# Linear attention per 128-row tile, the GpSimd masks moved, and the two layers reordered

## The chip, the cores and the metric

One Trainium2 chip, all 8 of its cores, one batch element on each. The metric is the device time in microseconds of the slowest core.

## The reference, cut to what matters

Each core has x of 256 rows by 128 channels. A causal linear attention (16 heads of 8 channels, 64 features a head) is normalised and added; then come two layers of windowed attention (8 heads of 64, window 64, a block sees itself and the block before) with a gated MLP, normalised and added.

```python
def _features(x, omega, quad_nodes, quad_weights):
    xn = x / jnp.maximum(jnp.linalg.norm(x, axis=-1, keepdims=True), 1e-12)
    proj = jnp.einsum('bhtd,rhdm->rbhtm', xn, omega)
    arg = jnp.clip(proj * sqrt_2s - s, -20.0, 20.0)
    feat = jnp.exp(arg) / np.sqrt(M) * jnp.sqrt(jnp.maximum(quad_weights, 0.0))
    ...
# causal: kv_cur and k_cur are running sums over t
ctx = jnp.einsum('bhtf,bhtfd->bhtd', q_ch, kv_cur)
den = jnp.maximum(jnp.einsum('bhtf,bhtf->bht', q_ch, k_cur), 1e-06)
out = (ctx / den) @ Wout + bout

def _layer(x, ...):
    q, k, v = jnp.split(shift_token(x) @ wqkv, 3, axis=-1)
    q, k = rotary_xpos(l2norm(q) * qs, l2norm(k) * ksc)
    x = x + local_attention(q, k, v) @ wo
    h = layernorm(shift_token(x)) * lg + lb
    a, g = jnp.split(h @ w1 + b1, 2, axis=-1)
    return x + (a * jax.nn.gelu(g)) @ w2 + b2

x = x + _layernorm(_L0_attn_ref(_layernorm(x), ...))
x = x + _layernorm(_L0_ffn_ref(_layernorm(x), ...))   # _layer twice
```

## The kernel before

The 256 rows are two tiles of 128 (u = 0, 1), and the five engines each run one hand-ordered list, tied by semaphores. The linear attention goes in four steps of four heads, each over both tiles: features on TensorE, exp on ScalarE, clip on VectorE, scores on TensorE, the causal mask (half of it by VectorE straight from PSUM, half by a ScalarE copy and a GpSimd multiply), and sums on TensorE. Tile 0's sums close with the last step, and only then come its division, projection and two norms, while TensorE finishes tile 1. The variance's eps and its power -0.5 are GpSimd's. In each layer the two tiles go through the same chain half a phase apart, and the order of the calls on each engine decides who waits. Matmuls of zeros (`idle`) fill some of TensorE's waits.

Of the kernel before, what the change touches and what calls it, by code (L numbers as in the profile page):

```python
# [113 lines left out]
def build(nc, x_in, first_in, feat_in, attn_in, rot_in, b_in, c_in, out):  # L114
    with ExitStack() as ctx:
# [7 lines left out]
        def pack_tile(pack, name):  # L123
# [41 lines left out]
        a_exp = sb("a_exp", [P, 2, 2, 2 * SEQ])  # L165
        a_f = sb("a_f", [P, 2, 2, 2 * SEQ])
        a_S = sb("a_S", [P, 2, 2, 2, SEQ + P])
# [39 lines left out]
            x_var x_rstd xn_ready xnT_ps xnT_sb aqk_ps av_ps aqk_sb asq_sb av_sb ass_ps  # L207
            ass_sb aln_sb arn_sb aqkn_sb feat_ps feat_exp feat_clip aS_ps aS_out aS_masked0 aS_masked1 aS_masked_last sums_ps ao_ps den_floored
# [10 lines left out]
         x_var, x_rstd, xn_ready, xnT_ps, xnT_sb, aqk_ps, av_ps, aqk_sb, asq_sb, av_sb, ass_ps,  # L219
         ass_sb, aln_sb, arn_sb, aqkn_sb, feat_ps, feat_exp, feat_clip, aS_ps, aS_out, aS_masked0, aS_masked1, aS_masked_last, sums_ps, ao_ps, den_floored,  # L220
# [10 lines left out]

        var_ready = [sem(f"var_ready{u}") for u in range(UPS)]
# [16 lines left out]
        feat_home = [cols((0, 1, 6, 7, 0, 1, 0, 1)[h], 0, BANK) for h in range(2 * STEPS_A)]  # L249
        aS_home = [ps[:, 2:4], ps[:, 4:6]]  # L250
        num_home, den_home = [cols(6 + u, 0, P) for u in tiles], [cols(6 + u, P, P) for u in tiles]
        y_home = [cols(0, 0, CH), cols(6, 0, CH)]
# [35 lines left out]
        def _(pool):  # L288
# [51 lines left out]
            def scores_masked(s):  # L340
                pool.wait_ge(aS_out, s + 1)
                if s == 0:
                    pool.wait_ge(attn_loaded, 16)
                diagonal = a_S[:, s % 2, 1].rearrange("p h (a t) -> p h a t", t=P)[:, :, 0:3:2]
                G.tensor_tensor(diagonal, diagonal,  # L345
                                attn["causal"][:, 0:P].unsqueeze(1).unsqueeze(1).broadcast_to([P, 2, 2, P]),
                                ALU.mult).then_inc(aS_masked1, 1)

            for s in range(STEPS_A - 1):
                scores_masked(s)  # L350

            def own_masked():
                pool.wait_ge(aS_out, STEPS_A)
                own = a_S[:, (STEPS_A - 1) % 2, 0, :, 2 * P:]
                G.tensor_tensor(own, own, attn["causal"][:, 0:P].unsqueeze(1).broadcast_to([P, 2, P]),
                                ALU.mult).then_inc(aS_masked1, 1)
# [30 lines left out]
            own_masked()  # L387
            inverse_root(0, LN_Y)
            inverse_root(0, LN_X1)
            inverse_root(1, LN_Y)  # L390
            inverse_root(1, LN_X1)
            keys_summed(0, 0)
            queries_summed(0, 0)
            values_gathered(0, 0)
            keys_summed(0, 1)
            queries_summed(0, 1)
# [7 lines left out]
            values_gathered(1, 0)  # L404
            keys_summed(1, 1)
            queries_summed(1, 1)
# [8 lines left out]
        def _(act):  # L415
# [30 lines left out]
            def features_exp(h):  # L446
                act.wait_ge(feat_ps, h + 1)
                if h == 0:
                    act.wait_ge(feat_ready, 3)
                    act.wait_ge(quad_root, 1)  # L450
                if h >= 4:
                    act.wait_ge(feat_clip, h - 3)
                A.activation(a_exp[:, h // 2 % 2, h % 2], feat_home[h], ACT.Exp,  # L453
                             bias=quad[:, 5:6], scale=quad[:, 1:2]).then_inc(feat_exp, 1)

            def scores_out(s):

                act.wait_ge(aS_ps, 2 * s + 2)
                if s >= 2:
                    act.wait_ge(ao_ps, s - 1)  # L460
                copy(a_S[:, s % 2, 1], aS_home[1][:, :, 0:3 * P]).then_inc(aS_out, 1)

            for h in range(4):
                features_exp(h)
            for s in range(STEPS_A - 2):
                scores_out(s)
                features_exp(2 * s + 4)
                features_exp(2 * s + 5)
            scores_out(STEPS_A - 2)

            def rest_out():
                act.wait_ge(aS_ps, 2 * STEPS_A + 1)
                copy(a_S[:, (STEPS_A - 1) % 2, 0, :, P:], aS_home[0][:, :, P:3 * P]).then_inc(aS_out, 1)
# [70 lines left out]
            rest_out()  # L544
            act.wait_ge(ones_ready, 2)
            hidden_low(0, 0)
            squares(0, 0, 1)
# [3 lines left out]
            values(0, 0)  # L551
            squares(0, 1, 1)
            values(0, 1)
            norms_inverted(0, 0, 1)
            squares(0, 1, 0)
            queries_turned(0, 0)
            keys_turned(0, 0)
            norms_inverted(0, 0, 0)
            norms_inverted(0, 1, 1)
            weights_exp(0, 0, 0)  # L560
            queries_turned(0, 1)
            keys_turned(0, 1)
            norms_inverted(0, 1, 0)
            weights_exp(0, 0, 1)
            weights_exp(0, 1, 0)
            out_turned(0, 0, 0)
            weights_exp(0, 1, 1)
# [15 lines left out]
            A.preload_act_table_set("natural_log_exp_and_others")  # L583
            squares(1, 0, 0)
            hidden_high(1)
            hidden_low(1, 1)
            squares(1, 1, 1)
# [3 lines left out]
            norms_inverted(1, 0, 0)  # L591
            queries_turned(1, 0)
            keys_turned(1, 0)
            values(1, 1)
            norms_inverted(1, 1, 1)
            weights_exp(1, 0, 0)
            queries_turned(1, 1)
            keys_turned(1, 1)
            norms_inverted(1, 1, 0)
            weights_exp(1, 0, 1)  # L600
            weights_exp(1, 1, 0)
            out_turned(1, 0, 0)
            weights_exp(1, 1, 1)
# [14 lines left out]
        def _(dve):  # L618
# [11 lines left out]
            def stats(t, u):  # L630

                V.bn_stats(st6[:, u, 0:6], t)
                dve.drain()
                V.bn_aggr(st2[:, u], st6[:, u, 0:6]).then_inc(var_ready[u], 1)  # L634
# [11 lines left out]
            last.then_inc(x_var, 1)  # L646
# [36 lines left out]
            def features_clip(h):  # L683
                dve.wait_ge(feat_exp, h + 1)
                if h == 0:
                    dve.wait_ge(prep_dve, 1)
                if h >= 4:
                    dve.wait_ge(aS_ps, h - 3)
                V.tensor_scalar(a_f[:, h // 2 % 2, h % 2], a_exp[:, h // 2 % 2, h % 2], quad[:, 6:7], quad[:, 7:8],  # L689
                                ALU.max, ALU.min).then_inc(feat_clip, 1)  # L690

            def scores_masked(s):

                dve.wait_ge(aS_ps, 2 * s + 1)
                if s >= 2:
                    dve.wait_ge(ao_ps, s - 1)
                mult(a_S[:, s % 2, 0], aS_home[0][:, :, 0:3 * P],
                     attn["causal"].unsqueeze(1).broadcast_to([P, 2, 3 * P])).then_inc(aS_masked0, 1)

            last_S = a_S[:, (STEPS_A - 1) % 2]  # L700

            def diagonal_masked(r):

                dve.wait_ge(aS_ps, 2 * (STEPS_A - 1) + r + 1)
                dve.wait_ge(ao_ps, STEPS_A - 2)
                mult(last_S[:, r, :, 0:P], aS_home[r][:, :, 0:P],
                     attn["causal"][:, 0:P].unsqueeze(1).broadcast_to([P, 2, P])).then_inc(aS_masked_last, 1)

            def rest_masked():

                dve.wait_ge(aS_ps, 2 * STEPS_A + 2)
                mult(last_S[:, 1, :, P:], aS_home[1][:, :, P:3 * P],
                     attn["causal"][:, P:].unsqueeze(1).broadcast_to([P, 2, 2 * P])).then_inc(aS_masked_last, 1)

            features_clip(0)
            features_clip(1)
            dve.wait_ge(attn_loaded, 16)
            for s in range(STEPS_A - 1):
                scores_masked(s)
                features_clip(2 * s + 2)  # L720
                features_clip(2 * s + 3)
                if s == 1:
                    dve.wait_ge(rot_loaded, 16)
                    V.tensor_copy(masks[:], rot["masks"].rearrange("p (u k) -> p u k", u=UPS).unsqueeze(2).broadcast_to(
                        [P, UPS, HP, KEYS])).then_inc(masks_ready, 1)
                    V.tensor_copy(ident_bf[:], ident).then_inc(masks_ready, 1)
            for r in range(2):
                diagonal_masked(r)
# [740 lines left out]
```

## Time and profile before

| | |
|---|---|
| median of 3 | 104.74 us |
| lowest and highest | 104.7 and 113.37 us |
| the profiled execution's own time | 105.1 us |
| its span, slowest core (all cores) | 103.3 us (102.5 to 103.3) |
| granted TensorE clock, by core | 0.987 to 1.000 |
| busy: PE, DVE, ACT, POOL | 88%, 67%, 53%, 37% |
| chain that ended last: PE, issue, ACT, DVE, DMA, POOL | 44%, 15%, 11%, 8%, 8%, 7% |

PE's busy time includes the matmuls of zeros (17.4 us of them, line 1020). The chain is the row of work, followed back from the last instruction, in which each piece released the next; "issue" in it is time in which an engine waited for nothing that the profile shows.

### The profile page before, as it was taken

The numbers are of one execution on the slowest core, as the hardware profiler recorded it, in microseconds if no ns is written. First come the engines' busy times: TensorE is split into PE (matmuls) and PEld (weight loads), VectorE is DVE, ScalarE is ACT, GpSimd is POOL, SyncE is SP. The second block draws the span as 40 slices with busy tenths as digits, with TensorE's granted clock in tenths as the row PEclk, the third lists the DMA queues.
The fourth block names the chain that finished last, engine by engine and source line by source line (L and its number), as shares of the span: only waits on it lengthen the run. The fifth ranks groups of instructions, "written<-read, shape, count | busy, mean of one in ns | idle before, by whom it ended". The sixth has DMA issues, their size and how long they took to land.

```text
span 103.3 us, 2148 instructions; the slowest of 8 cores (102.5 to 103.3 us)
## 1 busy us (share of the span) xinstructions
PE 90.9 (88%) x790; PEld 60.8 (59%) x790; DVE 69.4 (67%) x192; ACT 54.7 (53%) x127; POOL 37.7 (37%) x70
## 2 busy tenths in 40 slices
PE   5967996999999789979899999998998899999930
PEld 2315535669786234365688867943565779867820
DVE  1223746798387659999675576479889675577661
ACT  3113628838020037758976835475976976935500
POOL 6033994550522524776000034005766000133220
PEclk9999999999999999999999999999999999999999
DMA  0969999400000000000000000000000000000000
GB/s 16 285 169 327 285 347 298 162 6 0 6 0 3 0 6 0 3 0 3 0 0 0 6 0 0 0 0 0 6 0 3 0 0 0 6 0 0 0 25 25
DMA packets 1594, 5.14 MB, mean 50 GB/s; under 512 B 176, under 2 KB 688, under 8 KB 1328
## 3 DMA queue, kind: packets, MB, share of 16 engines
q1 hardware_dynamic: 1296, 4.57, 14.9%
q10 hardware_dynamic: 288, 0.44, 1.7%
q8 instruction: 6, 0.10, 0.4%
q14 instruction: 4, 0.03, 0.1%
HBM read 4.88 MB, written 0.13 MB: 48 GB/s over the span
## 4 chain that ended last, share of the span: by engine, by line
PE 44%; issue 15%; ACT 11%; DVE 8%; DMA 8%; POOL 7%; POOLq 3%; ACTq 0%; DVEq 0%
DMA feat_sb<-feat_in 8%; PE ps L1198 6%; PE ps L1061 6%; PE ps L1161 5%; PE ps L1226 5%; POOL rstd L303 5%; PE ps L1108 4%; PE ps L1020 4%; PE ps L1055 3%; ACT b_p L514 3%; PE ps L1207 3%; POOLq L302 2%; POOL xb L385 2%; ACT b_sq L488 2%; ACT b_qT L419 2%
## 5 line engine op out<-in xcount | busy, mean ns | idle before, releaser
L1020 PE MATMUL ps<-zeros 128*128 128x512 bf16 x60 | 17.4, 411 | 1.2 <-DVE zeros L636 1.2
L514 ACT ACTIVATE b_p<-ps,b_nb,b_rnn 128x128 f32<-128x128 f32 x32 | 12.0, 454 | 3.0 <-DVE b_nb L622 3.0
L1161 PE MATMUL ps<-b_sb,hT 128*128 128x512 f32 x24 | 11.9, 606 | 0.8 <-ACT hT L419 0.4
L1020 PEld LDWEIGHTS ps<-zeros 128*128 128x128 bf16 x60 | 6.3, 110 | 7.2 <-issue 2.6
L385 POOL TENSOR_TENSOR xb<-xa,c_sb 128x128 f32<-128x128 f32 x4 | 1.8, 454 | 22.4 <-DVE xa L625 22.4
L1198 PE MATMUL ps<-b_kT,b_qT 64*64 64x128 f32 (+1 forms) x96 | 7.8, 278 | 1.3 <-ACT b_kT L419 1.3
L360 POOL TENSOR_TENSOR b_ra<-b_ra,b_rb 128x512 f32<-128x512 f32 x4 | 5.1, 1270 | 9.4 <-DVE b_rb L622 9.3
L1061 PEld LDWEIGHTS ps<-a_f 64*128 64x128 f32 x72 | 5.4, 187 | 4.3 <-DVE a_f L689 3.1
L1198 PEld LDWEIGHTS ps<-b_kT,b_qT 64*64 64x64 f32 (+1 forms) x96 | 6.4, 151 | 2.4 <-ACT b_kT L419 2.3
L453 ACT ACTIVATE a_exp<-ps,quad 128x512 f32<-128x512 f32 x8 | 5.7, 774 | 3.9 <-PE ps L1055 3.9
L1061 PE MATMUL ps<-a_f 64*128 64x128 f32 (+1 forms) x72 | 6.6, 321 | 1.3 <-DVE a_f L689 1.3
L301 POOL TENSOR_TENSOR st<-st,eps_col 128x1 f32<-128x1 f32 (+1 forms) x11 | 2.1, 190 | 15.0 <-DVE st L634 8.6
L814 DVE TENSOR_REDUCE b_mx<-ps 128x4 f32<-128x512 f32 x8 | 5.5, 688 | 2.6 <-PE ps L1198 2.5
L1226 PE MATMUL ps<-b_v,b_pT 128*128 128x65 f32 (+1 forms) x64 | 7.1, 254 | 0.0
L488 ACT ACTIVATE b_sq<-ps 128x512 f32<-128x512 f32 x8 | 4.8, 596 | 4.1 <-PE ps L1161 4.1
L303 POOL TENSOR_TENSOR rstd<-st,pow_cols 128x1 f32<-128x1 f32 (+1 forms) x11 | 6.3, 570 | 1.6
L1226 PEld LDWEIGHTS ps<-b_v,b_pT 128*128 128x128 f32 (+1 forms) x64 | 6.0, 164 | 1.2 <-DVE b_pT L829 0.9
L1161 PEld LDWEIGHTS ps<-b_sb,hT 128*128 128x128 f32 x24 | 4.1, 195 | 4.4 <-issue 2.5
L345 POOL TENSOR_TENSOR a_S<-a_S,attn_sb 128x512 f32<-128x512 f32 x3 | 4.4, 1479 | 6.1 <-ACT a_S L419 6.1
L1270 PE MATMUL ps<-c_hT,c_sb 128*128 128x128 f32 (+1 forms) x48 | 6.4, 281 | 0.0
L795 DVE TENSOR_REDUCE b_ss<-b_sq 128x8 f32<-128x512 f32 x8 | 5.3, 678 | 1.1 <-ACT b_sq L488 1.1
L622 DVE TENSOR_TENSOR a_S<-ps,attn_sb 128x768 f32<-128x768 f32 (+2 forms) x6 | 4.3, 733 | 2.3 <-PE ps L1061 2.3
(133 smaller groups left out, 202.5 us busy)
## 6 DMA issues: line engine op xcount, KB each, us to landing
b_sb<-b_in SPq DMA_DIRECT2D x2, 1024.0 KB, 13.6
c_sb<-c_in SPq DMA_DIRECT2D x2, 601.0 KB, 14.9
rot_sb<-rot_in SPq DMA_DIRECT2D x1, 512.0 KB, 8.7
attn_sb<-attn_in SPq DMA_DIRECT2D x1, 448.0 KB, 7.7
first_sb<-first_in ACTq DMA_DIRECT2D x1, 256.0 KB, 3.6
feat_sb<-feat_in ACTq DMA_DIRECT2D x1, 170.0 KB, 7.9
x<-x_in SPq DMA_DIRECT2D x1, 128.0 KB, 3.4
result<-f_y SPq DMA_DIRECT2D x2, 64.0 KB, 1.6
```

The source lines that it names most:

```text
L303: return G.tensor_tensor(rstd[:, u:u + width], var, pow_cols[:, 1:2].broadcast_to([P, width]), ALU.pow)
L453: A.activation(a_exp[:, h // 2 % 2, h % 2], feat_home[h], ACT.Exp, bias=quad[:, 5:6], scale=quad[:, 1:2]).then_inc(feat_exp, 1)
L488: A.activation(b_sq[:, u, z], home[u], ACT.Square).then_inc(sq, 1)
L514: last = A.activation(b_p[:, u, n], s_home[u][half][:, (n % HP) * KEYS:(n % HP + 1) * KEYS], ACT.Exp, bias=b_nb[:, u, n:n + 1], scale=b_rn ...
L795: V.tensor_reduce(out=b_ss[:, u, z], in_=heads(b_sq[:, u, z]), axis=AXX, op=ALU.add).then_inc(ss, 1)
L814: V.tensor_reduce(out=b_mx[:, u, here], in_=s_home[u][half].rearrange("p (k j) -> p k j", j=KEYS), axis=AXX, op=ALU.min).then_inc(mx_sb, 1)
L1020: T.matmul(home, zeros[:, 0:P], zeros[:, 0:home.shape[-1]], start=True, stop=True)
L1061: return T.matmul(aS_home[r][:, hh, at:at + queries.stop - queries.start], f[rows, 1, keys * P:(keys + 1) * P], f[rows, 0, queries], start ...
L1161: T.matmul(home[u], hT[:, u * P:(u + 1) * P], b_w[l]["wqkv"][:, z * INNER:(z + 1) * INNER], start=True, stop=True).then_inc(done, 1)
L1198: last = T.matmul(s_home[u][half][queries, k * KEYS:(k + 1) * KEYS], b_qT[rows, u, k, queries], b_kT[rows, k, slots, :], start=False, stop ...
L1226: last = T.matmul(b_o_home[u][half][queries, at:at + VCOL], b_pT[:, u, n, queries], seen, start=True, stop=True)
L1270: last = T.matmul(home[u][c][0:HROWS[c]], c_w[l]["w1"][:, at:at + HROWS[c]], c_hT[:, u], start=True, stop=True)
```

## The change

Linear attention: the steps give way to tiles. Features of all 16 heads are made for tile 0, then for tile 1, exp writes `a_f` and the clip works in place. A tile's scores against its own keys and tile 1's against tile 0's keys become three sets of 16 blocks of 128x128. VectorE masks the own blocks; the past ones need no mask and are copied by ScalarE. Tile 0's division, projection, two norms, and its first transposes stand in the lists between tile 1's scores and sums. GpSimd masks nothing and makes the bfloat16 mask tables instead. eps is added by VectorE (`eps_added`), no longer by GpSimd. In the layers the calls are reordered on every engine, the scores of the two halves of the heads are interleaved by row group, tile 0's weighted sums are split into two halves of the queries, and in layer 1's end both tiles' gates and output matmuls are grouped.

```diff
@@ GpSimd
                 pool.wait_ge(ready, n)
                 var = st2[:, u:u + width, 1]
-                G.tensor_tensor(var, var, eps_col[:].broadcast_to([P, width]), ALU.add)
-                pool.drain()
                 return G.tensor_tensor(rstd[:, u:u + width], var, pow_cols[:, 1:2].broadcast_to([P, width]), ALU.pow)
...
-            def scores_masked(s):
-                pool.wait_ge(aS_out, s + 1)
...
+            def masks_made():
+                G.tensor_copy(masks[:], rot["masks"].rearrange("p (u k) -> p u k", u=UPS).unsqueeze(2).broadcast_to(
+                    [P, UPS, HP, KEYS])).then_inc(masks_ready, 1)
+                pool.wait_ge(first_loaded, 16)
+                G.tensor_copy(ident_bf[:], ident).then_inc(masks_ready, 1)
...
@@ ScalarE
+            def past_copied(half):
+
+                act.wait_ge(past_ps, half + 1)
+                copy(a_past[:, half].rearrange("p b h t -> p b (h t)"), past_home[half]).then_inc(past_out, 1)
...
+            affine(1, 1)
             gates_gelu(1, 0, 0)
             gates_gelu(1, 0, 1)
             gates_gelu(1, 0, 2)
-            affine(1, 1)
             gates_gelu(1, 1, 0)
...
@@ VectorE
+                V.bn_aggr(st2[:, u], st6[:, u, 0:6]).then_inc(mean_ready[u], 1)
+
+            def eps_added(u, n):
+
+                dve.wait_ge(mean_ready[u], n)
+                V.tensor_scalar(st2[:, u, 1:2], st2[:, u, 1:2], EPS, None, ALU.add).then_inc(var_ready[u], 1)
...
+            def causal(t, half):
+
+                dve.wait_ge(own_ps, 2 * t + half + 1)
+                if t == 0 and half == 0:
+                    dve.wait_ge(attn_loaded, 16)
+                mult(a_own[:, t, half], own_home[t][half].rearrange("p b (h t) -> p b h t", t=P),
+                     attn["causal"][:, 0:P].unsqueeze(1).unsqueeze(1).broadcast_to([P, 2, 4, P])).then_inc(own_masked, 1)
...
+            features_clip(0, 0)
+            features_clip(0, 1)
+            features_clip(0, 2)
+            features_clip(0, 3)
+            causal(0, 0)
+            causal(0, 1)
+            features_clip(1, 0)
+            features_clip(1, 1)
+            features_clip(1, 2)
+            features_clip(1, 3)
             inverted(0)
             divided(0)
-            rest_masked()
+            causal(1, 0)
             y_stats(0)
             y_less_mean(0)
+            causal(1, 1)
+            y_added(0)
+            x1_stats(0)
+            x1_normalised(0)
             inverted(1)
-            y_added(0)
             divided(1)
...
@@ TensorE
+            def pairs_scored(home, half, keys, queries):
+
+                for p in range(4):
+                    k, g = 2 * half + p % 2, p // 2
                     for hh in range(2):
+                        rows = slice(hh * A_FEAT, (hh + 1) * A_FEAT)
...
+                        last = T.matmul(home[:, hh, p * P:(p + 1) * P], kf, qf, start=True, stop=True)
+                return last
...
+                for k in range(HP):
+                    for half in range(2):
+                        rows = slice(half * DIM, (half + 1) * DIM)
+                        for queries, slots in windows:
+                            last = T.matmul(s_home[u][half][queries, k * KEYS:(k + 1) * KEYS],
+                                            b_qT[rows, u, k, queries], b_kT[rows, k, slots, :],
+                                            start=False, stop=k == HP - 1)
...
-                    for queries in (slice(0, WIN), slice(WIN, P)) if u else (slice(0, P),):
+                    for queries in (slice(0, WIN), slice(WIN, P)):
...
+            features(0)
+            features(1)
+            own_scores(0, 0)
+            own_scores(0, 1)
+            values(0, 0, 0)
+            values(0, 0, 1)
+            past_scores(0)
+            own_scores(1, 0)
+            past_scores(1)
+            own_scores(1, 1)
+            out_of_a(0, 0)
+            values(1, 0, 0)
+            values(1, 0, 1)
+            values(1, 1, 0)
+            values(1, 1, 1)
+            hidden_turned(0, 0, 1)
+            out_of_a(1, 4)
+            hidden_there(0, 0, 0)
+            project(0, 0, 2)
             project(0, 0, 1)
             project(0, 0, 0)
+            masked(0, 0, 0)
+            hidden_turned(0, 1, 0)
...
@@ TensorE, the end of layer 1
+            feed_forward(1, 0, 0, 0, 2)
+            feed_forward(1, 0, 0, 1, 0)
+            hidden_normal_turned(1, 1, 0)
+            feed_forward(1, 0, 1, 0, 0)
             feed_forward(1, 0, 1, 1, 0)
-            feed_forward(1, 0, 0, 0, 0)
-            feed_forward(1, 0, 0, 1, 0)
-            hidden_normal_turned(1, 1, 1)
-            fed_forward(1, 0, range(HCH - 1))
-            fed_forward(1, 0, (HCH - 1,))
             feed_forward(1, 1, 1, 0, 0)
             feed_forward(1, 1, 1, 1, 0)
             feed_forward(1, 1, 0, 0, 0)
             feed_forward(1, 1, 0, 1, 0)
+            fed_forward(1, 0, range(HCH - 1))
+            fed_forward(1, 0, (HCH - 1,))
             fed_forward(1, 1, range(HCH - 1))
             fed_forward(1, 1, (HCH - 1,))
```

## Rows read from the trace of the kernel before

**Rows 1.** Timeline of linear attention: start us, us, engine, line, operation, count, idle before.

```profile
20.06 0.96 DVE L622 TENSOR_TENSOR a_S<-ps,attn_sb 128x768 f32<-128x768 f32 x1 [0.63 <-PE ps L1061]
...
28.29 1.16 PE L1061 MATMUL ps<-a_f 64*128 64x128 f32 x16
...
38.41 0.35 DVE L628 TENSOR_SCALAR xc<-x,st,rstd 128x128 f32<-128x128 f32 x1 [0.99 <-POOL rstd L303]
```

**Rows 2.** Timeline of layer 0's attention.

```profile
45.19 1.71 PE L1198 MATMUL ps<-b_kT,b_qT 64*128 64x128 f32 x16 [0.72 <-ACT b_kT L419]
...
50.15 1.09 PE L1198 MATMUL ps<-b_kT,b_qT 64*64 64x128 f32 x16 [0.32 <-ACT b_kT L419]
...
54.69 1.11 PE L1226 MATMUL ps<-b_v,b_pT 128*128 128x65 f32 x8
```

**Rows 3.** Timeline of the end of layer 1.

```profile
96.72 1.06 ACT L541 ACTIVATE c_gelu<-ps,c_sb 128x128 f32<-128x128 f32 x3 [0.58 <-PE ps L1270]
...
100.05 0.19 POOL L301 TENSOR_TENSOR st<-st,eps_col 128x1 f32<-128x1 f32 x1 [1.71 <-DVE st L634]
```

More of the change, by code:

```diff
@@ L228, in build @@
         c_loaded = [sem(f"c_loaded{l}") for l in range(DEPTH)]
+        mean_ready = [sem(f"mean_ready{u}") for u in range(UPS)]
         var_ready = [sem(f"var_ready{u}") for u in range(UPS)]
@@ L248, in build @@
         qk_home, ss_home = [cols(4, 0, SEQ), cols(5, 0, SEQ)], [cols(2, 0, SEQ), cols(3, 0, SEQ)]
[L249 to L252, printed above, removed]
+        feat_home = [[cols(4 * t + k, 0, BANK) for k in range(4)] for t in tiles]
+        own_home = [[ps[:, 0:2], ps[:, 2:4]], [ps[:, 2:4], ps[:, 0:2]]]
+        past_home = [ps[:, 0:2], ps[:, 5:7]]
+        num_home, den_home = [cols(4 + 3 * u, 0, P) for u in tiles], [cols(4 + 3 * u, P, P) for u in tiles]
+        y_home = [cols(2, 0, CH), cols(6, 0, CH)]
         hT_home = [cols(4 * u, 0, P) for u in tiles]
@@ L444, in _, with features_exp @@
                 A.activation(a_rn[:, z], a_ss[:, z], ACT.Exp, scale=-0.5, bias=unshift_col[:]).then_inc(arn_sb, 1)
-            def features_exp(h):
-                act.wait_ge(feat_ps, h + 1)
-                if h == 0:
+            def features_exp(t, k):
+                act.wait_ge(feat_ps, 4 * t + k + 1)
+                if t == 0 and k == 0:
                     act.wait_ge(feat_ready, 3)
                     act.wait_ge(quad_root, 1)
-                if h >= 4:
-                    act.wait_ge(feat_clip, h - 3)
-                A.activation(a_exp[:, h // 2 % 2, h % 2], feat_home[h], ACT.Exp,
+                A.activation(a_f[:, t, k], feat_home[t][k], ACT.Exp,
                              bias=quad[:, 5:6], scale=quad[:, 1:2]).then_inc(feat_exp, 1)
[L456 to L473, printed above, removed]
+            def past_copied(half):
+                act.wait_ge(past_ps, half + 1)
+                copy(a_past[:, half].rearrange("p b h t -> p b (h t)"), past_home[half]).then_inc(past_out, 1)
             def hidden_low(l, u):
@@ L542, in gates_gelu @@
                              bias=c_w[l]["b1"][rows, HCH + c:HCH + c + 1]).then_inc(gelu_sb, 1)
-            rest_out()
+            features_exp(0, 0)
+            features_exp(0, 1)
+            features_exp(0, 2)
+            features_exp(0, 3)
+            features_exp(1, 0)
+            features_exp(1, 1)
+            features_exp(1, 2)
+            features_exp(1, 3)
+            past_copied(0)
+            past_copied(1)
             act.wait_ge(ones_ready, 2)
             hidden_low(0, 0)
+            values(0, 0)
             squares(0, 0, 1)
@@ L645, in _ @@
                 last = V.bn_aggr(st2[:, u], st6[:, u, 0:6])
-            last.then_inc(x_var, 1)
+            last.then_inc(x_mean, 1)
+            dve.wait_ge(x_mean, 1)
+            V.tensor_scalar(st2[:, :, 1], st2[:, :, 1], EPS, None, ALU.add).then_inc(x_var, 1)
             dve.wait_ge(x_rstd, 1)
@@ L681, in _, with features_clip @@
                     feat["a_bv"].rearrange("p (s i d) -> p s i d", s=STEPS_A, d=A_DIM)).then_inc(av_sb, 1)
-            def features_clip(h):
-                dve.wait_ge(feat_exp, h + 1)
-                if h == 0:
+            def features_clip(t, k):
+                dve.wait_ge(feat_exp, 4 * t + k + 1)
+                if t == 0 and k == 0:
                     dve.wait_ge(prep_dve, 1)
-                if h >= 4:
-                    dve.wait_ge(aS_ps, h - 3)
-                V.tensor_scalar(a_f[:, h // 2 % 2, h % 2], a_exp[:, h // 2 % 2, h % 2], quad[:, 6:7], quad[:, 7:8],
+                V.tensor_scalar(a_f[:, t, k], a_f[:, t, k], quad[:, 6:7], quad[:, 7:8],
@@ L709, in rest_masked @@
[L709 to L726, printed above, removed]
@@ L932, in _ @@
             exponent_bias(0, 1, 0)
+            weights_turned(0, 0, 1)
+            maximum(0, 1, 1)
+            exponent_bias(0, 1, 1)
             outputs(0, 0, 0)
[L934 to L936 removed]
             outputs(0, 0, 1)
@@ L1041, in _ @@
                          start=True, stop=True).then_inc(ass_ps, 1)
-            def features(h):
-                s, r = h // 2, h % 2
-                if h >= 4:
-                    pe.wait_ge(feat_exp, h - 3 if h < 6 else h - 1)
-                elif h == 2:
-                    pe.wait_ge(av_sb, UPS)
-                first_head = 2 * (STEP_ORDER[s] + 4 * r)
-                group = first_head * A_DIM // QUAD * QUAD
-                rows = slice(group, group + QUAD)
-                T.matmul(feat_home[h], omega_pad[rows, first_head:first_head + 2].rearrange("p a f -> p (a f)"),
-                         a_qkn[rows].rearrange("p z t -> p (z t)"), start=True, stop=True).then_inc(feat_ps, 1)
@@ L1058, in scores_of @@
-            def scores_of(f, r, hh, keys, queries):
-                rows = slice(hh * A_FEAT, (hh + 1) * A_FEAT)
-                at = keys * SEQ + queries.start - keys * P
-                return T.matmul(aS_home[r][:, hh, at:at + queries.stop - queries.start],
-                                f[rows, 1, keys * P:(keys + 1) * P], f[rows, 0, queries], start=True, stop=True)
-            def scores(s, r):
-                pe.wait_ge(feat_clip, 2 * s + r + 1)
-                if s:
-                    pe.wait_ge((aS_masked0, aS_out)[r], s)
-                f = a_f[:, s % 2, r].rearrange("p (z t) -> p z t", z=2)
-                for keys, queries in ((0, slice(0, SEQ)), (1, slice(P, SEQ))) if s < STEPS_A - 1 else ((0, slice(0, P)),):
-                    for hh in range(2):
-                        last = scores_of(f, r, hh, keys, queries)
-                last.then_inc(aS_ps, 1)
@@ L1076, in rest_of_scores, with features @@
-            def rest_of_scores(r):
-                pe.wait_ge(aS_masked_last, r + 1)
-                f = a_f[:, (STEPS_A - 1) % 2, r].rearrange("p (z t) -> p z t", z=2)
-                for keys in range(UPS):
-                    for hh in range(2):
-                        last = scores_of(f, r, hh, keys, slice(P, SEQ))
-                last.then_inc(aS_ps, 1)
-            def values(s, u):
-                last_step = s == STEPS_A - 1
-                if last_step:
-                    pe.wait_ge(aS_masked_last, 3 if u else 2)
-                    if u:
-                        pe.wait_ge(aS_masked1, STEPS_A)
-                else:
-                    pe.wait_ge(aS_masked0, s + 1)
-                    pe.wait_ge(aS_masked1, s + 1)
-                if s == 0 and u == 0:
+            def features(t):
+                if t:
+                    pe.wait_ge(av_sb, UPS)
+                for h in range(8):
+                    step, r = h // 2, h % 2
+                    first_head = 2 * (STEP_ORDER[step] + 4 * r)
+                    group = first_head * A_DIM // QUAD * QUAD
+                    rows = slice(group, group + QUAD)
+                    home = feat_home[t][h % 4][:, h // 4 * SEQ:(h // 4 + 1) * SEQ]
+                    last = T.matmul(home.rearrange("p (z t) -> p z t", z=2),
+                                    omega_pad[rows, first_head:first_head + 2].rearrange("p a f -> p (a f)"),
+                                    a_qkn[rows, :, t * P:(t + 1) * P], start=True, stop=True)
+                    if h >= 4:
+                        last.then_inc(feat_ps, 1)
@@ new lines, in own_scores, with past_scores @@
+            def own_scores(t, half):
+                pe.wait_ge(feat_clip, 4 * t + 2 * half + 2)
+                if t:
+                    if half:
+                        pe.wait_ge(past_out, 1)
+                    else:
+                        pe.wait_ge(own_masked, 2)
+                pairs_scored(own_home[t][half], half, t, t).then_inc(own_ps, 1)
+            def past_scores(half):
+                pe.wait_ge(feat_clip, 4 + 2 * half + 2)
+                if half:
+                    pe.wait_ge(feat_exp, 7)
+                else:
+                    pe.wait_ge(own_masked, 1)
+                pairs_scored(past_home[half], half, 0, 1).then_inc(past_ps, 1)
@@ L1096, in values @@
+            def values(t, keys, half):
+                first = half == 0 and keys == 0
+                final = half == 1 and keys == t
+                if t == 0 and half == 0:
                     pe.wait_ge(av_sb, UPS)
                     pe.wait_ge(v_ones, 1)
-                    pe.wait_ge(feat_exp, 4)
-                for home in (den_home[u], num_home[u]):
-                    for keys in range(u + 1):
+                    pe.wait_ge(feat_exp, 5)
+                if t == keys:
+                    pe.wait_ge(own_masked, 2 * t + half + 1)
+                else:
+                    pe.wait_ge(past_out, half + 1)
+                    if half == 0:
+                        pe.wait_ge(feat_exp, 8)
+                weights = a_own[:, t, half] if t == keys else a_past[:, half]
+                for s in (half, half + 2):
+                    for home in (den_home[t], num_home[t]):
@@ L1102, in values @@
                         for i in range(4):
                             hh, r = i // 2, i % 2
-                            block = keys * SEQ + (u - keys) * P
                             at = (s * 4 + i) * QUAD
-                            v = a_v[:, keys, at:at + QUAD] if home is num_home[u] else a_one[:, s * QUAD:(s + 1) * QUAD]
-                            last = T.matmul(home[i * QUAD:(i + 1) * QUAD], v, a_S[:, s % 2, r, hh, block:block + P],
-                                            start=s == 0 and keys == 0 and home is den_home[u],
-                                            stop=last_step and keys == u and home is num_home[u])
@@ L1111, in values @@
-                if last_step:
-                    last.then_inc(sums_ps, 1)
-                elif u:
-                    last.then_inc(ao_ps, 1)
-            def out_biased(u):
+                            v = a_v[:, keys, at:at + QUAD] if home is num_home[t] else a_one[:, s * QUAD:(s + 1) * QUAD]
+                            last = T.matmul(home[i * QUAD:(i + 1) * QUAD], v, weights[:, hh, s // 2 * 2 + r],
+                                            start=first and s == 0 and home is den_home[t],
+                                            stop=final and s == 3 and home is num_home[t])
@@ L1118, in out_biased, with out_of_a @@
+                if final:
+                    last.then_inc(sums_ps, 1)
+            def out_of_a(u, idles):
+                if u:
+                    pe.wait_ge(past_out, 2)
+                    idle(idles, b_q_home[1])
+                else:
+                    pe.wait_ge(own_masked, 3)
                 T.matmul(y_home[u], ident, attn["a_bout"], start=True, stop=False)
-            def out_of_a(u):
                 pe.wait_ge(ao_sb, u + 1)
@@ L1123, in out_of_a @@
                          start=False, stop=True).then_inc(ay_ps, 1)
-            idle(12, feat_home[0])
+            idle(12, feat_home[0][0])
             pe.wait_ge(omega_ready, 2)
             pe.wait_ge(aqkn_sb, 2)
-            for h in range(4):
-                features(h)
-            for r in range(2):
-                scores(0, r)
-            for s in range(1, STEPS_A - 1):
-                for r in range(2):
-                    features(2 * s + 2 + r)
-                for r in range(2):
-                    scores(s, r)
-                for u in tiles:
-                    values(s - 1, u)
-            for r in range(2):
-                scores(STEPS_A - 1, r)
-            out_biased(0)
-            values(STEPS_A - 2, 0)
-            values(STEPS_A - 1, 0)
             def hidden_turned(l, u, idles):
+                if l == 0 and u == 0:
+                    pe.wait_ge(own_masked, 4)
                 idle(idles, b_q_home[u])
@@ L1194, in scores_b @@
                     (slice(0, WIN), slice(1, 3)), (slice(WIN, P), slice(1, 4, 2))]
-                rows = slice(half * DIM, (half + 1) * DIM)
                 for k in range(HP):
-                    for queries, slots in windows:
-                        last = T.matmul(s_home[u][half][queries, k * KEYS:(k + 1) * KEYS],
-                                        b_qT[rows, u, k, queries], b_kT[rows, k, slots, :],
-                                        start=False, stop=k == HP - 1)
-                last.then_inc(s_ps, 1)
+                    for half in range(2):
[4 more added lines that the diff above has]
+                                            start=False, stop=k == HP - 1)
+                        if k == HP - 1:
+                            last.then_inc(s_ps, 1)
             def weights_turned(l, u, half, idles):
@@ L1307, in _ @@
-            scores_b(0, 0, 1)
-            masked(0, 1, 1)
-            queries_turned(0, 1, 3)
-            keys_turned(0, 1, 0)
-            weights_turned(0, 0, 0, 0)
-            scores_b(0, 1, 0)
+            keys_turned(0, 0, 0)
+            queries_turned(0, 0, 0)
+            masked(0, 1, 1)
+            scores_b(0, 0)
+            queries_turned(0, 1, 0)
+            masked(0, 1, 0)
+            keys_turned(0, 1, 3)
+            weights_turned(0, 0, 0, 1)
+            scores_b(0, 1)
+            weights_turned(0, 0, 1, 1)
@@ L1313, in _ @@
             weighted(0, 0, 0, 0)
-            scores_b(0, 1, 1)
-            weights_turned(0, 0, 1, 0)
+            weighted(0, 0, 1, 0)
+            weights_turned(0, 1, 0, 0)
             out_turned(0, 0, 0, 0)
-            weighted(0, 0, 1, 3)
-            weights_turned(0, 1, 0, 0)
-            projected(0, 0, 0, 0)
             out_turned(0, 0, 1, 0)
@@ L1350, in _ @@
             project(1, 0, 2)
+            masked(1, 0, 0)
             hidden_there(1, 1, 0)
+            project(1, 1, 0)
             project(1, 1, 1)
-            masked(1, 0, 0)
-            project(1, 1, 0)
-            project(1, 1, 2)
-            queries_turned(1, 0, 0)
             keys_turned(1, 0, 0)
             masked(1, 0, 1)
+            queries_turned(1, 0, 1)
+            project(1, 1, 2)
+            scores_b(1, 0)
+            masked(1, 1, 1)
             masked(1, 1, 0)
-            scores_b(1, 0, 0)
-            scores_b(1, 0, 1)
-            masked(1, 1, 1)
-            queries_turned(1, 1, 3)
-            keys_turned(1, 1, 0)
-            weights_turned(1, 0, 0, 0)
-            scores_b(1, 1, 0)
+            queries_turned(1, 1, 0)
+            keys_turned(1, 1, 4)
+            weights_turned(1, 0, 0, 1)
+            scores_b(1, 1)
+            weights_turned(1, 0, 1, 0)
             weighted(1, 0, 0, 0)
-            scores_b(1, 1, 1)
-            weights_turned(1, 0, 1, 0)
+            weighted(1, 0, 1, 1)
+            weights_turned(1, 1, 0, 0)
             out_turned(1, 0, 0, 0)
-            weighted(1, 0, 1, 3)
-            weights_turned(1, 1, 0, 0)
-            projected(1, 0, 0, 0)
             out_turned(1, 0, 1, 0)
             weights_turned(1, 1, 1, 0)
+            projected(1, 0, 0, 0)
             weighted(1, 1, 0, 0)
+            weighted(1, 1, 1, 0)
             projected(1, 0, 1, 0)
-            weighted(1, 1, 1, 0)
             out_turned(1, 1, 0, 0)
+            out_turned(1, 1, 1, 0)
             shifted(1, 0, 0)
-            out_turned(1, 1, 1, 2)
             projected(1, 1, 0, 0)
             projected(1, 1, 1, 0)
-            hidden_normal_turned(1, 0, 0)
-            shifted(1, 1, 0)
-            feed_forward(1, 0, 1, 0, 1)
-            feed_forward(1, 0, 1, 1, 0)
-            feed_forward(1, 0, 0, 0, 0)
-            feed_forward(1, 0, 0, 1, 0)
-            hidden_normal_turned(1, 1, 1)
-            fed_forward(1, 0, range(HCH - 1))
-            fed_forward(1, 0, (HCH - 1,))
+            shifted(1, 1, 1)
+            hidden_normal_turned(1, 0, 1)
+            feed_forward(1, 0, 0, 0, 2)
+            feed_forward(1, 0, 0, 1, 0)
+            hidden_normal_turned(1, 1, 0)
+            feed_forward(1, 0, 1, 0, 0)
+            feed_forward(1, 0, 1, 1, 0)
             feed_forward(1, 1, 1, 0, 0)
```

183 lines of the change are left out of this document (70 added, 113 removed).

## The prediction

> In the linear attention TensorE is busy nearly without a gap, and the change leaves it the same columns to multiply. What it moves is tile 0's tail, out of the stretch after the sums. But layer 0 starts in earnest only once tile 1 is normalised, at 38.41 us [rows 1]. Playing the new lists with the old durations (a set of 16 score instructions 1.16 us, a mask of 1024 elements about 1.3 us by the 0.96 us for 768) I get tile 1's sums closed at about 32.7 us and its normalised x at about 38.5 us: no gain there. Tile 0's projections come some 1.5 us earlier, which the rotations on VectorE and the sums on GpSimd mostly absorb; the first scores should start at about 44.4 us instead of 45.19.
>
> In each layer the two halves' scores now alternate row groups. The linear attention, which alternates them, takes 1.16 us for 16 instructions where tile 0 of the layer takes 1.71, so 0.5 us is saved there, and perhaps 0.5 us of twice 1.09 on tile 1; the split weighted sums should fall from 1.11 to some 0.65 us [rows 2]. ScalarE's exps and VectorE's reductions share that path, so I count 0.8 us in layer 0 (the earlier start among it) and 1.0 us in layer 1. eps on VectorE drops GpSimd's 0.19 us and its drain for a small operation and a semaphore, about 0.1 us at four norms on the chain: 0.4 us [rows 3].
>
> Against that, layer 1's end now runs tile 0's three gelus, 1.06 us, after tile 1's affine, so the last gelu ends later; net of overlap I charge 0.6 us [rows 3]. Sum: 104.7 - 0.8 - 1.0 - 0.4 + 0.6, or about 103.1 us.
>
> The strongest way to the other side: VectorE, which takes over all masks and the eps, delays tile 1's sums and layer 1's end loses the full 1.06 us with nothing gained in the attention, giving 106 us.
>
> I predict 103.1 us, with a range of 101.2 to 105.0 us. Chances: faster by over 2% 0.40, within 2% 0.52, slower by over 2% 0.08.

## The result, and the profile after

The kernel after takes 100.84 us (median of 4, 99.76 to 101.19) against 104.81 us: a ratio of 0.9607 with a 95% interval from 0.9515 to 0.9699, or 4.0 us less. The ratio is taken over the fast executions, and one of the kernel before, at 113.37 us, was in the slower state and is not among them. The profiled execution took 99.76 us. From its page, the lines on span, busy time, the 40 slices of TensorE and its clock, and the chain:

```profile
span 98.0 us, 2235 instructions; the slowest of 8 cores (97.0 to 98.0 us)
PE 84.2 (86%) x854; PEld 56.7 (58%) x854; DVE 70.0 (71%) x199; ACT 53.6 (55%) x125; POOL 32.7 (33%) x57
PE   5997995799998959978989999999698999998910
PE 40%; DVE 24%; issue 13%; ACT 8%; DMA 8%; POOL 4%; POOLq 1%; ACTq 0%; DVEq 0%
```

VectorE's share of the chain went from 8% to 24%, and GpSimd's from 7% to 4%. The timeline of the linear attention after, where [rows 1] stood before:

```profile
13.55 2.01 PE L1025 MATMUL ps<-a_qkn,omega_pad 32*128 32x256 f32 x32
...
16.77 1.16 PE L1039 MATMUL ps<-a_f 64*128 64x128 f32 x16 [1.21 <-DVE a_f L676]
...
21.90 3.84 PE L1039 MATMUL ps<-a_f 64*128 64x128 f32 x64
...
26.31 0.43 PE L1083 MATMUL ps<-a_past,a_one 128*32 128x128 f32 x8
...
29.61 0.40 PE L1083 MATMUL ps<-a_own,a_v 128*32 128x128 f32 x8
...
30.25 0.35 DVE L610 TENSOR_SCALAR xc<-x,st,rstd 128x128 f32<-128x128 f32 x1 [0.66 <-POOL rstd L304]
...
32.58 2.81 PE L1123 MATMUL ps<-b_sb,hT 128*128 128x512 f32 x6
...
36.41 0.34 DVE L610 TENSOR_SCALAR xc<-x,st,rstd 128x128 f32<-128x128 f32 x1
```

All features are made in one burst of 2.01 us (L1025) and TensorE then waits 1.21 us for the first clip. The sums (L1083) run without a gap from 26.31 us and close at 30.01 us. Tile 0's first projections (L1123) start at 32.58 us, and the normalisation of tile 1's x at 36.41 instead of 38.41. Before, the features came in four portions. The first two ran together (1.44 us for 8 instructions), and the other two stood between the scores, both in the chain; the same timeline of the kernel before:

```profile
13.80 1.44 PE L1055 MATMUL ps<-a_qkn,omega_pad 32*128 32x512 f32 x8
...
18.03 1.13 PE L1055 MATMUL ps<-a_qkn,omega_pad 32*128 32x512 f32 x4
...
22.11 1.13 PE L1055 MATMUL ps<-a_qkn,omega_pad 32*128 32x512 f32 x4
...
31.27 0.62 PE L1108 MATMUL ps<-a_S,a_v 128*32 128x128 f32 x16
```

Tile 0's first projections started at 36.59 us there. The same stretch, from the first features to the closed sums, in one row of each kernel, before and then after: its length, then busy time and count of TensorE (PE), its weight loads (PEld), VectorE (DVE), ScalarE (ACT) and GpSimd (POOL), then the granted clock, the share of the DMA engines and GB/s:

```profile
13.80:31.90 18.10, 16.79 (x286) 12.26 (x286) 12.27 (x23) 8.71 (x12) 8.02 (x13) 1.00 0.31 101
13.50:30.00 16.50, 14.58 (x326) 12.89 (x325) 12.70 (x25) 7.51 (x10) 5.43 (x13) 1.00 0.35 114
```

TensorE is busy for 2.2 us less and idle for 0.6 us more.

Layer 0's attention after, beside [rows 2]. The packed scores of both halves take 1.16 us for tile 0 and 1.10 us for tile 1, where they took 1.71 and twice 1.09. The last row is the start of the addition of tile 1's attention:

```profile
42.55 1.16 PE L1161 MATMUL ps<-b_kT,b_qT 64*128 64x128 f32 x16 [0.61 <-ACT b_qT L408]
...
46.97 1.10 PE L1161 MATMUL ps<-b_kT,b_qT 64*64 64x128 f32 x32
...
57.53 0.29 DVE L607 TENSOR_TENSOR xa<-xc,ps 128x128 f32<-128x128 f32 x1 [0.16 <-PE ps L1208]
```

The end of layer 1, beside [rows 3]. The six gelus run back to back. From the variance (ready at 94.48 + 0.18 = 94.66) to the power on GpSimd are 0.27 us, with the small VectorE operation that adds eps between them; 0.42 us lay between them before:

```profile
90.29 1.74 ACT L514 ACTIVATE c_gelu<-ps,c_sb 128x128 f32<-128x128 f32 x6
...
94.48 0.18 DVE L616 BATCH_NORM_AGGREGATE st<-st 128x2 f32<-128x6 f32 x1
94.70 0.15 DVE L621 TENSOR_SCALAR st<-st 128x1 f32<-128x1 f32 x1
...
94.93 0.55 POOL L304 TENSOR_TENSOR rstd<-st,pow_cols 128x1 f32<-128x1 f32 x1 [0.44 <-DVE st L621]
```

### The profile page after: what moved, and what is told of

It is laid out like the page before. It is cut to its first block, busy times and chain, and to the rows that moved or that the text cites. A ratio compares the mean times of both kernels' runs of the same rounds, so it can differ in the third digit from the quotient of the medians.

```text
span 98.0 us, 2235 instructions; the slowest of 8 cores (97.0 to 98.0 us)
## 1 busy us (share of the span) xinstructions
PE 84.2 (86%) x854; PEld 56.7 (58%) x854; DVE 70.0 (71%) x199; ACT 53.6 (55%) x125; POOL 32.7 (33%) x57
## 4 chain that ended last, share of the span: by engine, by line
PE 40%; DVE 24%; issue 13%; ACT 8%; DMA 8%; POOL 4%; POOLq 1%; ACTq 0%; DVEq 0%
DMA feat_sb<-feat_in 8%; PE ps L1039 5%; PE ps L1208 4%; PE ps L1161 3%; PE ps L991 3%; PE ps L1234 3%; PE ps L1123 3%; PE ps L1171 3%; DVE b_mx L772 3%; PE ps L1190 2%; PE ps L1199 2%; POOL rstd L304 2%; ACT a_f L440 2%; DVE b_ra L604 2%; DVE b_rb L604 2%
## 5 line engine op out<-in xcount | busy, mean ns | idle before, releaser
L1123 PE MATMUL ps<-b_sb,hT 128*128 128x512 f32 x24 | 11.8, 605 | 0.2 <-ACT hT L408 0.2
L1039 PE MATMUL ps<-a_f 64*128 64x128 f32 x96 | 6.2, 278 | 1.7 <-DVE a_f L676 1.7
L440 ACT ACTIVATE a_f<-ps,quad 128x512 f32<-128x512 f32 x8 | 5.5, 786 | 2.0 <-PE ps L1025 2.0
L356 POOL TENSOR_TENSOR b_rot<-b_ra,b_rb 128x512 f32<-128x512 f32 x4 | 5.5, 1364 | 3.0 <-DVE b_rb L604 2.8
L1234 PEld LDWEIGHTS ps<-c_hT,c_sb 128*128 128x128 f32 (+1 forms) x48 | 5.6, 179 | 0.9 <-issue 0.7
L1123 PEld LDWEIGHTS ps<-b_sb,hT 128*128 128x128 f32 x24 | 4.1, 192 | 3.5 <-issue 2.6
L1128 PE MATMUL ps<-first_sb,b_rot 128*128 128x128 f32 x32 | 4.9, 279 | 1.4 <-DVE b_rot L604 1.2
L676 DVE TENSOR_SCALAR a_f<-a_f,quad 128x512 f32<-128x512 f32 x8 | 4.6, 625 | 1.8 <-ACT a_f L440 1.7
L1128 PEld LDWEIGHTS ps<-first_sb,b_rot 128*128 128x128 f32 x32 | 3.6, 141 | 4.0 <-DVE b_rot L604 3.2
L1171 PE MATMUL ps<-first_sb,b_p 128*128 128x128 f32 x32 | 5.2, 286 | 0.6 <-ACT b_p L487 0.4
L408 ACT ACTIVATE hT<-ps 64x128 f32<-64x128 f32 x6 | 1.6, 271 | 7.5 <-PE ps L1110 7.4
```

The lines of the kernel that those rows point to most:

```text
L356: G.tensor_tensor(b_rot[:, u, 0], b_ra[:, u, 0], b_rb[:, u, 0], ALU.add).then_inc(q_sum, 1)
L440: A.activation(a_f[:, t, k], feat_home[t][k], ACT.Exp, bias=quad[:, 5:6], scale=quad[:, 1:2]).then_inc(feat_exp, 1)
L1039: last = T.matmul(home[:, hh, p * P:(p + 1) * P], kf, qf, start=True, stop=True)
L1123: T.matmul(home[u], hT[:, u * P:(u + 1) * P], b_w[l]["wqkv"][:, z * INNER:(z + 1) * INNER], start=True, stop=True).then_inc(done, 1)
L1128: last = T.transpose(where[:, k * P:(k + 1) * P], b_rot[:, u, z, k * P:(k + 1) * P], ident)
L1171: last = T.transpose(pT_home[u][half][:, n * P:(n + 1) * P], b_p[:, u, half * HP + n], ident)
```

## The experiments

The theories. A: the gain is shared by the linear attention, whose sums close earlier, and the layers. B: it is the layers alone. C: it is the linear attention alone. Within each part: is it TensorE's shorter work or the order of the calls?

### Each half of the change alone

`lin_only` has the new linear attention and eps on VectorE, and the layers of before:

```diff
@@ TensorE; the lists of the other engines likewise
             hidden_turned(0, 0, 1)
             out_of_a(1, 4)
-            hidden_there(0, 0, 0)
-            project(0, 0, 2)
+            hidden_there(0, 0, 1)
             project(0, 0, 1)
...
```

> The new linear attention and eps on VectorE, with the layers' lists and forms of before. Theory A (about half of the 4 us comes from the linear attention, whose sums close 1.9 us earlier, and the rest from the layers): 102.5 us, and the normalised x of tile 1 ends near 36.8 us as in the kernel after. Rival B (the layers' packed scores and order are all that counts, since they wait on ScalarE and VectorE anyhow): 104.3 us or more. Rival C (the linear attention is nearly all of it): 101.2 us or less.

Measured: 102.35 us, ratio 0.9765 (0.9707 to 0.9823), a gain of 2.35% where the whole change gains 3.93%.

`layers_only` has the new lists, interleaved scores and split sums in the layers, on the old linear attention with eps on GpSimd:

```diff
             out_of_a(1)
             hidden_turned(0, 0, 4)
-            hidden_there(0, 0, 1)
+            hidden_there(0, 0, 0)
+            project(0, 0, 2)
             project(0, 0, 1)
             project(0, 0, 0)
+            masked(0, 0, 0)
...
```

> The layers' new lists, interleaved scores and split weighted sums, on the linear attention of before and eps on GpSimd. Theory A: 102.3 us, and with the other half it adds up to the whole gain. Rival B: 101.3 us or less. Rival C: 104.2 us or more.

Measured: 103.41 us, ratio 0.9874 (0.9832 to 0.9916). Both B and C fall: each half has a gain clear of noise, and neither has the whole. Stage lengths in us, from the starts and ends of the rows on one core of each kernel whose mean granted clock was 1.000 (before 7, after 1, the two halves 4). The first scores, the additions of the attention and the last sum, which is VectorE's addition of the last output, are taken at their starts:

| stage | before | after | linear attention alone | layers alone |
|---|---|---|---|---|
| first features to sums closed | 18.1 | 16.5 | 16.5 | 18.0 |
| to tile 1's x normalised | 6.9 | 6.7 | 6.2 | 8.9 |
| to layer 0's first scores | 6.4 | 5.8 | 6.3 | 5.8 |
| to tile 1's attention added | 16.5 | 15.0 | 16.5 | 15.0 |
| to the same in layer 1 | 30.7 | 29.2 | 30.6 | 29.4 |
| to layer 1's last sum | 6.7 | 7.0 | 6.6 | 6.9 |
| to the end | 4.2 | 4.2 | 4.1 | 4.4 |
| together | 89.5 | 84.4 | 86.8 | 88.4 |

The halves save 2.7 and 1.1 us on these cores, 5.1 together. The missing 1.3 us is in the second and third stage, which have to be read as one, since the new layer lists move tile 0's rotation of the keys from behind tile 1's normalisation to ahead of it. From the sums closed to layer 0's first scores it takes 13.3 us before, 12.5 with the new linear attention alone, 12.5 with both, and 14.7 with the new layers alone. So the new layer lists gain nothing here, and they cost 1.4 us when tile 0 is not early. From the timeline of core 4 of the kernel with the new layers alone, tile 1's scores of layer 0 in their packed form:

```profile
45.34 1.16 PE L1199 MATMUL ps<-b_kT,b_qT 64*128 64x128 f32 x16 [0.61 <-ACT b_qT L419]
49.76 1.10 PE L1199 MATMUL ps<-b_kT,b_qT 64*64 64x128 f32 x32
```

### The packing of the scores undone

```diff
-                for k in range(HP):
-                    for half in range(2):
+                for half in range(2):
+                    for k in range(HP):
                         rows = slice(half * DIM, (half + 1) * DIM)
```

> The kernel after with each tile's scores made for one half of the heads and then for the other, all else kept; TensorE gets 0.55 us (tile 0) and 1.08 us (tile 1) more in each layer. If the packing is what the layers gained: 102.5 us or more, some 0.8 us a layer. If the order of the calls and the earlier start gained it, and the packing hides behind the exps of ScalarE: 101.2 us or less.

Measured: 101.53 us, ratio 0.9711 (0.9644 to 0.9778), between the two. It is 0.7 us more than the kernel after by the medians and 1.1 us by the ratios, whose intervals overlap. From the timeline of its core 1, layer 0 and layer 1 (four ranges of time):

```profile
42.18 1.68 PE L1161 MATMUL ps<-b_kT,b_qT 64*128 64x128 f32 x16 [0.61 <-ACT b_qT L408]
...
47.11 1.59 PE L1161 MATMUL ps<-b_kT,b_qT 64*64 64x128 f32 x32
...
58.03 0.29 DVE L607 TENSOR_TENSOR xa<-xc,ps 128x128 f32<-128x128 f32 x1 [0.16 <-PE ps L1208]
...
87.99 0.29 DVE L607 TENSOR_TENSOR xa<-xc,ps 128x128 f32<-128x128 f32 x1 [0.33 <-PE ps L1208]
```

TensorE spends 0.52 us more on tile 0's scores (1.68 against 1.16) and 0.49 us more on tile 1's (1.59 against 1.10), not the 1.08 us expected for tile 1. In layer 0 from the first scores to the attention added it takes 15.85 us instead of 15.0 us, on all eight cores: the packing is worth 0.9 us there. From there to the same point of layer 1 it takes 29.96 us instead of 29.24, and 29.96 to 30.00 us on seven of the eight cores: it is worth 0.7 us there. Core 5 is the exception, with 29.12 us. Its rows part from the others where an operation of VectorE that took 1.80 us on the other seven took 0.69 us on it (the last section shows them). So the packing is worth some 1.6 us of the 3.0 us that these two stages save in the table. The remaining 1.4 us belongs to the order of the calls, the split weighted sums and eps together, which were not run apart.

### Tile 0's tail behind tile 1's sums

```diff
@@ TensorE
             own_scores(1, 1)
-            out_of_a(0, 0)
             values(1, 0, 0)
...
             values(1, 1, 1)
-            hidden_turned(0, 0, 1)
+            out_of_a(0, 0)
             out_of_a(1, 4)
+            hidden_turned(0, 0, 1)
@@ VectorE
+            causal(1, 0)
+            causal(1, 1)
             inverted(0)
             divided(0)
-            causal(1, 0)
             y_stats(0)
...
```

> The kernel after with tile 0's division, projection and norms put behind tile 1's masks and sums, in the order that the kernel before had there. If the linear attention gained by having tile 0's tail inside tile 1's work: about 102.8 us, and the normalised x of tile 1 ends 1 to 2 us later. If it gained by TensorE's shorter list alone (features packed four row groups deep and made before the first clip): 101.2 us or less, and tile 1's x ends within 0.5 us of the kernel after.

Measured: 105.13 us, ratio 1.0034 (1.0006 to 1.0062): the whole gain is gone, more than either expected. The busy time by stretch on its core 1 shows why (the columns as in the rows of the result: length, busy time and count by engine, granted clock, DMA):

```profile
30.00:33.00 3.00, 1.48 (x10) 0.90 (x8) 2.42 (x9) 0.00 (x0) 0.56 (x1) 1.00 0.00 0
33.00:35.00 2.00, 0.70 (x3) 0.32 (x3) 1.36 (x8) 0.00 (x0) 0.76 (x2) 0.96 0.01 4
35.00:37.00 2.00, 1.30 (x2) 0.69 (x3) 1.45 (x6) 0.27 (x1) 0.33 (x1) 0.50 0.00 0
37.00:39.00 2.00, 2.00 (x4) 0.80 (x3) 0.15 (x1) 0.60 (x1) 0.00 (x0) 0.50 0.00 0
```

```profile
36.17 5.46 PE L1123 MATMUL ps<-b_sb,hT 128*128 128x512 f32 x6 [0.58 <-DVE hT L732]
```

TensorE was busy 1.48 of 3.00 us and 0.70 of 2.00 us, and then had the 1.2 GHz level just as tile 0's three projections came, which took 5.46 us instead of 2.81. In all eleven executions of this kernel every core had a mean clock between 0.948 and 0.983, where the kernel after had 0.974 to 1.000. So this run mixes the order with the clock, and was repeated with the gaps filled:

```diff
-            out_of_a(1, 4)
-            hidden_turned(0, 0, 1)
+            out_of_a(1, 11)
+            hidden_turned(0, 0, 6)
```

> The late tail again, with 7 and 5 more matmuls of zeros in TensorE's two gaps behind tile 1's sums, where the last run's trace shows the granted clock fall to its 1.2 GHz level from 35 to 40 us. If the late tail itself costs the time: 102.8 us or more, tile 1's normalised x ends 1.5 us or more later than the 36.8 us of the kernel after. If the fallen clock was most of the cost: 101.8 us or less, with the clock at 1.00 through the stage and x within 1 us of the kernel after.

Measured: 103.11 us, ratio 0.9872 (0.9842 to 0.9903), with the clock at 1.00 through the stage. Twelve matmuls of zeros gave back 2.0 us. What is left against the kernel after is 2.3 us. In the traces the sums close 0.6 us sooner than in the kernel after (15.83 us behind the first features instead of 16.47), and layer 0's first scores then come 3.7 us later behind them (16.2 us instead of 12.5). From the timeline of its core 3, where tile 1's second variance, with eps, is there at 36.44 + 0.15 = 36.59 us:

```profile
36.44 0.15 DVE L621 TENSOR_SCALAR st<-st 128x1 f32<-128x1 f32 x1
37.48 0.61 POOL L366 COPY b_vb<-b_v 64x512 f32<-64x512 f32 x1 [2.58 <-ACT b_v L408]
38.20 0.69 DVE L604 TENSOR_TENSOR b_ra<-ps,t_cos 128x512 f32<-128x512 f32 x1 [1.61 <-ACT b_sq L461]
38.25 0.55 POOL L304 TENSOR_TENSOR rstd<-st,pow_cols 128x1 f32<-128x1 f32 x1 [0.16 <-issue]
38.81 0.68 DVE L604 TENSOR_TENSOR b_rb<-ps,t_sin 128x512 f32<-128x512 f32 x1
39.41 0.34 DVE L610 TENSOR_SCALAR xc<-x,st,rstd 128x128 f32<-128x128 f32 x1
```

Tile 1's variance waits here for tile 0's work: GpSimd's list has the gather of tile 0's values ahead of this power (1.66 us from variance to power), and VectorE's list the rotation of tile 0's keys ahead of the normalisation. An early tile 0 is what lets these two stand there.

### TensorE's time put back

```diff
                     pe.wait_ge(own_masked, 1)
+                    idle(10, past_home[0][:, 0])
                 pairs_scored(past_home[half], half, 0, 1).then_inc(past_ps, 1)
```

> The kernel after with ten matmuls of zeros (2.15 us) ahead of the scores of tile 1's queries with tile 0's keys, which is the time that TensorE's list had between the scores before for the late features. If TensorE's list sets the end of the linear attention: 102.6 us or more, tile 1's sums close 2 us later at about 32 us. If VectorE's chain of clips, masks and norms sets it: 101.5 us or less.

Measured: 102.74 us, ratio 0.9831 (0.9782 to 0.988), 1.9 us more than the kernel after. From the timeline of its core 2, whose features start at 13.06:

```profile
31.38 0.40 PE L1084 MATMUL ps<-a_own,a_v 128*32 128x128 f32 x8
...
44.32 1.16 PE L1162 MATMUL ps<-b_kT,b_qT 64*128 64x128 f32 x16 [0.61 <-ACT b_qT L408]
```

The sums close 18.7 us after the first features (31.78 - 13.06) instead of 16.5, and everything behind them moves by the same 2.2 us. So TensorE's list sets the end of this stage from these scores on. Ahead of them, in the kernel after, it waited for VectorE three times, 1.9 us in all (1.21, 0.47 and 0.18 us). That the features' old place cost the time was not run by itself: the zeros stand in for them.

## Why the prediction missed

The main cause of the outcome, 100.84 against 104.81 us: TensorE's list in the linear attention is shorter, and the layers' packed scores and new order are worth more than was forecast. On cores that kept their clock the traces save 5.1 us. Of these, 1.6 us lie between the first features and the last sum (16.5 us instead of 18.1), 0.8 us from there to layer 0's first scores (12.5 instead of 13.3), and 3.0 us from those scores to tile 1's attention added in layer 1 (44.2 instead of 47.2), of which the packing is worth 1.6; the end of layer 1 loses 0.3. With the new linear attention and the eps on VectorE alone the kernel took 102.35 us, with the new layers alone 103.41 us.

- **"The linear attention gains nothing" (the sums closed at 32.7 us, tile 1's x normalised at 38.5 us): wrong, and the step that failed first.** They closed at 30.01 us, where the kernel before had 31.89, and x was normalised at 36.4 us. The premise was that TensorE has the same columns, and so the same time. The columns are the same, the time is not: TensorE was busy for 14.58 us instead of 16.79. Most of the difference is in the features. Before, two late portions stood between the scores and took 1.06 us each in the chain, 4 instructions of 512 columns on two of the four 32-row groups. After, all features, 32 instructions of 256 columns, take 2.01 us in all four row groups and end before the first clip is there; together they took 3.7 us before. The forecast also laid the duration of a short set end to end, 1.16 us for 16 scores. In an unbroken run 64 score instructions took 3.84 us, 0.96 us for 16, and 128 sum instructions 3.7 us, 0.92 us for 32, where 32 alone had taken 1.08. That TensorE's time moves the end of the stage was tested: with ten matmuls of zeros (2.15 us) put between the scores, the sums closed 2.2 us later and the kernel took 102.74 us.
- **That tile 0's projections come 1.5 us earlier and this is mostly absorbed: the size wrong, the absorption right.** They started at 32.58 us instead of 36.59, 4.0 us earlier, and from the closed sums to layer 0's first scores only 0.8 us arrived (12.5 us instead of 13.3, the cheaper eps of tile 1's two norms among it), with the layers of before as with the new ones. But the new layer lists, which set tile 0's key rotation and the gather of its values ahead of tile 1's norm, need the early tile: on the old linear attention they took 14.7 us. With tile 0's tail put late in the kernel after, and TensorE kept busy, the kernel took 103.11 us.
- **The layers' gain, 0.8 and 1.0 us: right in kind, too small.** From the first scores to tile 1's attention added, layer 0 takes 15.0 us instead of 16.5, and the stretch from there to the same point of layer 1 takes 29.2 instead of 30.7, 1.5 us less in each; layer 0's first scores also came 2.6 us earlier (42.55 instead of 45.19), not 0.8. The packing was sized well: with it alone undone the scores took 1.68 and 1.59 us a layer instead of 1.16 and 1.10, so 0.5 us a tile, as forecast. The split weighted sums took 0.69 us, forecast 0.65. Without the packing the kernel took 101.53 us, and the traces lost 0.9 us in layer 0 and 0.7 in layer 1. The other 1.4 us are the order of the calls, the split sums and eps together, which were not run apart; for the order of the calls the forecast has no term. The Trainium skill, "TensorE: Matmul & The Clock Gate", Part 3 on packing small matmuls, says that matmuls in different row groups run concurrently and that a weight load overlaps a running matmul only if the row group differs; the 1.68 us that became 1.16 us agree.
- **eps on VectorE: right in kind, 0.15 us a norm and not 0.1.** From the variance to the power on GpSimd lay 0.42 us before and 0.27 us after. It was not run alone, but with the new linear attention alone the layers kept their old lists and differed in eps only, and each of the three stages that hold their norms was 0.1 us shorter.
- **The charge of 0.6 us for layer 1's end: near.** From the last attention sum to the last output sum it took 7.0 us instead of 6.7, and 6.55 us with the new linear attention alone, which has the old order and the eps on VectorE, so the order costs some 0.5 us. The gelus now run six in a row in 1.74 us, where twice three took 1.06 us each.
- **The danger that VectorE's masks delay tile 1's sums: did not come.** TensorE waited 1.9 us for VectorE's clips and masks up to 21 us, and then not at all until the sums closed; a mask of 1024 elements took 1.22 us against 1.3 forecast.

## What to carry to other kernels

When work is moved between phases, price each instruction by an unbroken run of its kind, not by a short set laid end to end, and ask which of TensorE's row groups stand empty: the same columns can take half the time. An early tile is worth what the lists behind it do with it; change the lists with it, and test the two halves apart, since they need not add up. Look at every core before a stage is called unchanged: with the packing undone, the core with the highest mean clock was the one core of eight on which layer 1 took no longer. An experiment that opens a gap in TensorE's work has to be read with the granted clock beside it.

## What the runs showed of the hardware that was not expected

A gap of TensorE cost more than its length. With tile 0's tail put behind tile 1's sums, TensorE was busy 2.2 of 5 us on core 1, its clock then stood at the 1.2 GHz level from about 35 to 41.5 us (on core 7 from about 36 to 39.5), and the kernel took 105.13 us; with twelve matmuls of zeros more in these gaps the clock stayed at 1.00 and it took 103.11 us.

VectorE and GpSimd can hold each other up. In layer 1 the new order lets a multiplication of 128x512 on VectorE and one on GpSimd start together. In the kernel after, on all eight cores, VectorE's took 1.80 us (first two rows, core 1). With the packing of the scores undone it did so on seven cores, and on core 5 GpSimd's took 1.83 us and VectorE's 0.69 (last two rows). In the kernel before VectorE's never took more than 0.72 us:

```profile
67.70 1.26 POOL L356 TENSOR_TENSOR b_rot<-b_ra,b_rb 128x512 f32<-128x512 f32 x1
67.70 1.80 DVE L604 TENSOR_TENSOR b_rot<-b_ra,b_rn 128x512 f32<-128x512 f32 x1
```

```profile
67.83 1.83 POOL L356 TENSOR_TENSOR b_rot<-b_ra,b_rb 128x512 f32<-128x512 f32 x1
67.83 0.69 DVE L604 TENSOR_TENSOR b_rot<-b_ra,b_rn 128x512 f32<-128x512 f32 x1
```

Core 5 went from one attention sum to the next in 29.12 us, the other seven in 29.96 to 30.00. By this difference the kernel after may lose some 0.8 us here, which is an estimate; keeping the two apart wasn't tried.

The new linear attention can lose the clock too. With the new linear attention and the old layers, of two cores of the same execution, core 6 (first fence) stood at the 1.2 GHz level from about 18.5 to 22 us and core 4 (second) did not. The rows give the stretch and its length, busy time and count of TensorE, its weight loads, VectorE, ScalarE and GpSimd, then the granted clock, the share of the DMA engines and GB/s:

```profile
17.50:19.50 2.00, 1.53 (x18) 1.40 (x16) 1.64 (x3) 2.00 (x4) 0.20 (x1) 0.75 0.48 179
19.50:21.50 2.00, 2.00 (x40) 1.68 (x40) 1.70 (x3) 0.31 (x1) 0.00 (x0) 0.50 0.00 0
```

```profile
17.50:19.50 2.00, 1.62 (x33) 1.46 (x37) 1.87 (x3) 2.00 (x4) 0.00 (x0) 1.00 0.50 193
19.50:21.50 2.00, 1.82 (x58) 1.35 (x51) 2.00 (x4) 0.06 (x1) 0.00 (x0) 1.00 0.00 0
```

On core 6 the sums closed 17.5 us behind the first features, on core 4 16.5 us, and their spans were 101.0 and 99.7 us. In the stretch ahead, 15.5 to 17.5 us, TensorE was busy 1.07 and 1.16 of 2.00 us. The kernel after has the same gap behind its features. In the profiled execution its sums closed after 16.5 us on all eight cores. In the other three executions one to three cores stood at 98.3 to 99.4 us with mean clocks of 0.974 to 0.983, while the others stood between 97.2 and 97.9 us, so part of the 5 us that its undisturbed cores gained is not in the 4.0 us of the median. Where the clock fell on these cores isn't known, and that filling the gap at 15.6 to 16.8 us would give this back wasn't tried.
